# Attention values copied out by ScalarE, row sums in a ring bank, reciprocal on eight turned columns, the causal mask of the maximum added on VectorE

## The diff under test

PV banks are read out by a new step RAW, an ACT copy into attn_raw, planned right behind the last PV of a tile, and the next PV into that bank waits for this copy. SUM takes a ring bank of its own. DVE turns the sums in blocks of 32 by 32, takes the reciprocal of one column of each block (128x8), and turns that back, broadcast; the product reads attn_raw and these. The matmul that added the causal mask to the scores of step S is left out: where a chunk holds the diagonal, DVE adds the mask and takes the maximum in one instruction, which writes the sum back to the bank. The plan places SUM of tiles 0 to 4 one group of four blocks earlier, and moves steps at the end of a pass: scores of tile 2 now come behind the last SUM, ahead of the last Y. The ring's places are padded to a multiple of six in each plan, and the first six places of a pass wait for the bank's last user alone. The rotated projections have two slots, not four, and two tiles, not three, are projected early in the first pass. In the diff, ring_no + 1 is renamed ready_no throughout; those lines are left out, as is the making of the constants, where one float32 identity is dropped for a view of the other.

```diff
 STAGE_SLOTS = 4
+ROT_SLOTS = 2
 DIAG_SLOTS = 4
 GROUP = 4
 AHEAD = 6
 S_AHEAD = 3
-EARLY = 3
+EARLY = 2
 LEAD = 24
 
...
-                timed.append((GROUP * (g + 2) + 3.9, ("SUM", u)) if u < tiles - 1 else (end + 3.9, ("SUM", u)))
+                timed.append((GROUP * (g + 2 if u >= 5 else g + 1) + 3.9, ("SUM", u)) if u < tiles - 1 else (end + 3.9, ("SUM", u)))
                 if u < tiles - 1:
                     timed.append((GROUP * (g + 3) + 1.5, ("Y", u)))
             if which == "body":
                 for t in range(AHEAD):
                     proj = end - 32 + 4 * t if t < STAGE_SLOTS else end - 10 + 2 * (t - STAGE_SLOTS)
-                    turn = end - 11.5 + t if t < STAGE_SLOTS else end - 2 + t - STAGE_SLOTS
+                    turn = end - 11.5 + t if t < STAGE_SLOTS else end + 2 * (t - STAGE_SLOTS)
                     tile(t, proj, proj + 4.5, turn)
                 for u in range(S_AHEAD):
-                    scores(u, end - 7 + 2.6 * u, end - 4.6 + 2.6 * u)
+                    scores(u, *[(end - 7, end - 5), (end - 3.5, end - 1.5), (end + 5, end + 6)][u])
             timed.sort(key=lambda x: x[0])
             self.steps = []
             groups = end // GROUP
             for g in range(groups + 1):
                 top = GROUP * (g + 1) if g < groups else 1e9
-                mine = [s for at, s in timed if GROUP * g <= at < top and s[0] != "SUM"]
+                mine = [s for at, s in timed if GROUP * g <= at < top and s[0] != "SUM" and g < groups]
                 sums = [s for at, s in timed if GROUP * g <= at < top and s[0] == "SUM"]
                 n = min(GROUP, end - GROUP * g)
                 for i in range(n):
@@ -133,17 +134,20 @@
                         self.steps.append(("ACC", GROUP * g + i - 2))
                     self.steps += mine[len(mine) * i // n:len(mine) * (i + 1) // n]
                 if n <= 0:
-                    self.steps += [("ACC", i) for i in range(end - 2, end)]
-                    self.steps += mine
+                    self.steps += [("ACC", i) for i in range(end - 2, end)] + [s for at, s in timed if end <= at < end + 1]
                 if g >= 1:
                     for i in range(GROUP * (g - 1), min(GROUP * g, end)):
                         u, j = self.blocks[i]
-                        if j == 0 and u >= 2 and ("SUM", u - 2) not in self.steps:
-                            self.steps.append(("SUM", u - 2))
                         self.steps.append(("PV", i))
+                        if j == u:
+                            self.steps.append(("RAW", u))
                         if which == "body" and i == self.start[tiles - 1] + AHEAD - 1:
                             self.steps.append(("MOVE",))
-                self.steps += [s for s in sums if s not in self.steps]
+                if g == groups:
+                    self.steps += [s for at, s in timed if end + 1 <= at < end + 4.5]
+                    self.steps += [s for at, s in timed if end + 4.5 <= at]
+                else:
+                    self.steps += sums
             if which == "last":
                 at = self.steps.index(("ST", end - 2 * GROUP))
                 self.steps[at:at] = [("LN", 0)]
...
 
+    def occupant(self, e):
+
+
+        back = e - RING
+        while self.places[back] is None:
+            back -= RING
+        engine, n = self.emptied[self.places[back]]
+        return engine, n - self.n_emptied[engine]
+
     def chunks(self, u):
 
...
                         t, i = s[1], plan.tile_no[s[1]]
                         pool.wait_ge(rope_mul, count("tile2", 2 * i + 2))
-                        pool.wait_ge(stage_hi, count("tile2", 2 * max(i - STAGE_SLOTS + 1, 0)))
-                        nc.gpsimd.tensor_tensor(rotated[:, t % STAGE_SLOTS, :], rope_a[:, :], rope_b[:, :], ALU.add).then_inc(rot_ready, 1)
+                        pool.wait_ge(stage_hi, count("tile2", 2 * (i - ROT_SLOTS + 1) if i >= ROT_SLOTS else 0))
+                        pool.wait_ge(stage_lo, count("tile3", 3 * (i - ROT_SLOTS + 1) if i >= ROT_SLOTS else 0))
+                        nc.gpsimd.tensor_tensor(rotated[:, t % ROT_SLOTS, :], rope_a[:, :], rope_b[:, :], ALU.add).then_inc(rot_ready, 1)
                     elif s[0] == "PART":
 
                         t = s[1]
                         pool.wait_ge(stage_hi, count("tile2", 2 * plan.tile_no[t] + 2))
...
                         pool.wait_ge(exp_done, count("block", i + 1))
                         if j == 1:
-                            pool.wait_ge(sum_ready, count("unit", u - 1))
+                            pool.wait_ge(ring_ready, count("ring", plan.ready_no["SUM", u - 2] if u >= 2 else 0))
...
                                        ).then_inc(ring_emptied["act"], 1)
+                    elif s[0] == "RAW":
+                        u = s[1]
+                        act.wait_ge(pv_done, count("block", plan.start[u + 1]))
+                        act.wait_ge(attn_ready, count("unit", u - 1))
+                        nc.scalar.copy(attn_raw[:, u % 2, :], attn_bank[u % 2][:, 0:PAIRS * P]).then_inc(attn_raw_ready, 1)
                     elif s[0] == "LNT":
...
 
                         _, u, h, c = s
                         src = ring_bank[plan.bank(s)][:, 0:plan.width(u, c)]
-                        dve.wait_ge(ring_ready, count("ring", plan.ring_no[s] + 1))
-                        if plan.chunks(u) == 1:
-                            nc.vector.tensor_reduce(neg_max[:, u % DIAG_SLOTS, h:h + 1], src, AX_X, ALU.max,
-                                                    negate=True).then_inc(ring_emptied["dve"], 1)
+                        dve.wait_ge(ring_ready, count("ring", plan.ready_no[s]))
+                        cell = chunk_max[:, u % 2, h, c:c + 1]
+                        if c < plan.chunks(u) - 1:
+                            nc.vector.tensor_reduce(cell, src, AX_X, ALU.max).then_inc(ring_emptied["dve"], 1)
                         else:
-                            nc.vector.tensor_reduce(chunk_max[:, u % 2, h, c:c + 1], src, AX_X, ALU.max).then_inc(ring_emptied["dve"], 1)
+                            dve.sem_inc(ln_step)
+                            nc.vector.tensor_tensor_reduce(src, src, causal[:, CHUNK - plan.width(u, c):CHUNK], 1.0, MASKED,
+                                                           ALU.add, ALU.max, cell).then_inc(ring_emptied["dve"], 1)
                     elif s[0] == "D":
 
                         u = s[1]
                         slot, n = u % DIAG_SLOTS, plan.chunks(u)
                         dve.wait_ge(ring_emptied["dve"], count("dve", plan.emptied["S", u, G - 1, n - 1][1]))
-                        if n > 1:
-                            nc.vector.tensor_reduce(neg_max[:, slot, :], chunk_max[:, u % 2, :, 0:n], AX_X, ALU.max,
-                                                    negate=True).then_inc(neg_done, 1)
-                            dve.wait_ge(neg_done, count("multi", plan.multi_no[u] + 1))
+                        nc.vector.tensor_reduce(neg_max[:, slot, :], chunk_max[:, u % 2, :, 0:n], AX_X, ALU.max,
+                                                negate=True).then_inc(neg_done, 1)
+                        dve.wait_ge(neg_done, count("diag", plan.diag_no[u] + 1))
                         old = plan.start[(u - DIAG_SLOTS) % TILES + 1] - 1
-                        dve.wait_ge(ring_ready, count("ring", plan.ring_no["ST", old] + 1 if plan.blocks and u != S_AHEAD else 0))
-                        nc.vector.tensor_tensor(diag[:, slot, :, :], ident[:, :].unsqueeze(1).broadcast_to([P, G, P]),
+                        dve.wait_ge(ring_ready, count("ring", plan.ready_no["ST", old] if plan.blocks and u != S_AHEAD else 0))
+                        nc.vector.tensor_tensor(diag[:, slot, :, :], ident.unsqueeze(1).broadcast_to([P, G, P]),
                                                 neg_max[:, slot, :].unsqueeze(2).broadcast_to([P, G, P]), ALU.mult).then_inc(diag_ready, 1)
                     elif s[0] == "SUM":
 
                         u = s[1]
-                        dve.wait_ge(sum_ready, count("unit", u + 1))
                         dve.wait_ge(attn_ready, count("unit", u))
-                        nc.vector.reciprocal(recipT[:, :], attn_bank[u % 2][:, PAIRS * P:2 * PAIRS * P]).then_inc(recip_done, 1)
-                        dve.wait_ge(recip_done, count("unit", u + 1))
-                        dve.wait_ge(pv_done, count("block", plan.start[u + 1]))
-                        dve.wait_ge(ring_ready, count("ring", plan.ring_no["Y", u - 2] + 1 if u >= 2 else 0))
-                        nc.vector.tensor_tensor(attnT[:, u % 2, :], attn_bank[u % 2][:, 0:PAIRS * P], recipT[:, :],
+                        dve.wait_ge(ring_ready, count("ring", plan.ready_no[s]))
+                        nc.vector.transpose(recipT[:, :], ring_bank[plan.bank(s)][:, 0:PAIRS * P]).then_inc(ring_emptied["dve"], 1)
+                        dve.wait_ge(ring_emptied["dve"], count("dve", plan.emptied[s][1]))
```

(62 more changed lines are left out.)

31 lines of the change are left out of this document (15 added, 16 removed).

## The program it belongs to

```python
x = x + 0.5 * ffn(layernorm(x))        # w_down @ (silu(gate) * up), hidden size 768, integer weights / 127
x = x + attention(layernorm(x))
x = x + 0.5 * ffn(layernorm(x))

# attention, with rope on q and k
scores = einsum('bkgqd,bkpd->bkgqp', qg, k) * D ** -0.5
scores = where(causal, scores, -1e30)
probs = softmax(scores, axis=-1)
out = einsum('bkgqp,bkpd->bkgqd', probs, v)
return out.transpose(0, 2, 1, 3).reshape(b, s, H * D) @ Wo
```

## Where the time went without the edit

| what | value |
|---|---|
| time, median of 3 runs | 2687.36 us (2680.89 to 2696.07) |
| profiled execution, its own time | 2685.95 us |
| its span in the profile | 2684.1 us |
| mean granted TensorE clock | 0.962 |
| PE busy | 2470.4 us (92%), 13604 matmuls |
| DVE busy | 1512.6 us (56%) |
| ACT busy | 992.3 us (37%) |
| POOL busy | 1682.7 us (63%) |

### Its profile

One profiled execution on the slowest core, in us unless ns is written; L12 is line 12 of the kernel. 1 busy time (PEld: TensorE's weight loads), 2 busy tenths in 40 slices (PEclk: granted clock), 3 DMA queues, 4 the chain that ended last, 5 costly groups with the idle time before them and its releaser, 6 DMA issues.

```text
span 2684.1 us, 49155 instructions
## 1 busy us (share of the span) xinstructions
PE 2470.4 (92%) x13604; PEld 1717.2 (64%) x13604; DVE 1512.6 (56%) x2618; ACT 992.3 (37%) x2003; POOL 1682.7 (63%) x1620
## 2 busy tenths in 40 slices
PE   7889997999889998999988899979998999889988
PEld 6656664666566665666866566646665666556667
DVE  5656645655455645664555666456645665456544
ACT  4423342333333332333433333423343333333333
POOL 5437784677567774676434477836774677657764
PEclk9989998999999998999988999989998999999989
DMA  4000000000000000000100000000000000000000
GB/s 122 1 1 1 1 1 2 1 1 1 2 1 1 1 1 1 2 1 1 47 18 1 1 1 1 2 2 2 1 1 2 1 1 1 1 1 1 1 1 32
DMA packets 11660, 17.83 MB, mean 7 GB/s; under 512 B 496, under 2 KB 10224, under 8 KB 11376
## 3 DMA queue, kind: packets, MB, share of 16 engines
q1 hardware_dynamic: 8448, 8.39, 1.0%
q0 software_dynamic: 1088, 3.67, 0.5%
q10 hardware_dynamic: 1840, 2.36, 0.3%
HBM read 10.22 MB, written 4.19 MB: 5 GB/s over the span
## 4 chain that ended last, share of the span: by engine, by line
PE 75%; issue 11%; DVE 7%; POOL 6%; DVEq 0%; ACT 0%; POOLq 0%; ACTq 0%
PE bank L963 18%; PE bank L948 18%; PE bank L946 11%; PE bank L934 9%; PE bank L909 7%; DVE recipT L767 5%; PE bank L982 5%; POOL split L451 3%; PE bank L974 2%; PE bank L920 2%; DVE attnT L771 1%; PE bank L937 1%; POOL work L493 1%; PE bank L951 1%; PE bank L868 1%
## 5 line engine op out<-in xcount | busy, mean ns | idle before, releaser
L493 POOL TENSOR_TENSOR work<-work 128x512 f32<-128x512 f32 x960 | 1244.0, 1297 | 318.0 <-PE bank L974 205.7
L602 ACT ACTIVATE work<-bank 128x512 f32<-128x512 f32 x1088 | 650.2, 599 | 1149.1 <-PE bank L948 555.6
L748 DVE TENSOR_REDUCE chunk_max<-bank 128x1 f32<-128x512 f32 (+2 forms) x1152 | 678.2, 619 | 399.9 <-PE bank L934 296.7
L948 PE MATMUL bank<-split 128*128 128x512 f32 x2176 | 692.1, 400 | 0.0
L963 PE MATMUL bank<-work,values 128*64 128x256 f32 x4352 | 544.2, 390 | 84.1 <-DVE attnT L771 84.1
L946 PE MATMUL bank<-diag,ones_r 128*128 128x512 f32 x1088 | 518.1, 476 | 19.2 <-issue 12.3
L948 PEld LDWEIGHTS bank<-split 128*128 128x128 f32 x2176 | 418.7, 192 | 69.3
L934 PE MATMUL bank<-split 128*128 128x512 f32 (+2 forms) x1280 | 460.7, 403 | 0.2
L963 PEld LDWEIGHTS bank<-work,values 128*64 128x64 f32 x4352 | 288.3, 138 | 265.2 <-issue 135.6
L469 POOL TENSOR_TENSOR rotated<-rope_a,rope_b 128x320 f32<-128x320 f32 x128 | 111.4, 871 | 366.9 <-DVE rope_b L736 366.6
L767 DVE RECIPROCAL recipT<-bank 128x256 f32<-128x256 f32 x128 | 225.0, 1757 | 159.7 <-PE bank L974 158.5
(11 more groups left out here) (76 smaller groups left out, 2068.6 us busy)
## 6 DMA issues: line engine op xcount, KB each, us to landing
res<-in_L_attn_hidden_states SPq DMA_DIRECT2D x8, 512.0 KB, 3.7
out<-res SPq DMA_DIRECT2D x8, 512.0 KB, 2.9
wqkv<-in_L_attn_Wq POOLq DMA_DIRECT2D x2, 512.0 KB, 8.8
wout<-in_L_attn_Wo POOLq DMA_DIRECT2D x4, 256.0 KB, 11.2
work<-in_L_ffn_w_gate ACTq DMA_DIRECT2D x1, 768.0 KB, 4.9
work<-in_L_ffn_w_up ACTq DMA_DIRECT2D x1, 768.0 KB, 8.0
work<-in_L_ffn_w_down ACTq DMA_DIRECT2D x1, 768.0 KB, 11.9
cos_t<-rope_cos POOLq DMA_DIRECT2D x1, 512.0 KB, 13.9
```

What stands on the lines that cost most here:

```text
L493: nc.gpsimd.tensor_tensor(row_acc[:, u % 2, :], probsT[:, i % P_SLOTS, :], other, ALU.add).then_inc(added, 1)
L602: nc.scalar.activation(probsT[:, i % P_SLOTS, :], ring_bank[plan.bank(s)][:, :], ACT.Exp).then_inc(exp_done, 1)
L748: nc.vector.tensor_reduce(chunk_max[:, u % 2, h, c:c + 1], src, AX_X, ALU.max).then_inc(ring_emptied["dve"], 1)
L948: last = nc.tensor.matmul(sb_, keys[:, part, j * P:(j + 1) * P], queries[:, :, u * P:(u + 1) * P], start=False, stop=(part == 1 and j < u))
```

## Measured

Run time went down by 5.6%.

The changed kernel takes 2538.3 us, median of 4 runs (2537.56 to 2539.77), against 2689.38 us before (2680.89 to 2696.07, 4 runs): a ratio of 0.944, 95% interval 0.9412 to 0.9469. That is 151 us less.

The account below looks back on a forecast made before the run. TensorE was taken to set the end, busy 2470.4 of 2684.1 us. Terms of 84 + 25 + 20 + 25 = 154 us off 2687 gave 2533 us; predicted 2535 us, range 2475 to 2610.

Parts of the forecast that it names:

- Taking the bank's release off the chain: TensorE's waits before the values matmuls: ACT's copy frees the bank without sums, reciprocal and product; 84 us gone.
- The short reciprocal and scores before the last output: TensorE's waits before the output matmuls: reciprocal on 8 columns, scores between sums and last output; about 25 of 33 us go.
- The mask matmul at 0.04 us each: 512 mask matmuls leave TensorE, the next matmul starting 0.04 us after each: about 20 us, not 119.3 us.
- The clock, 25 us: Granted clock over the span: 102 us lost to its lower level; fewer stops give back a quarter, 25 us.
- The copy, at no cost to the chain: ACT copies the attention bank out after a tile's last values matmul; its 128 copies allowed for only in the range.
- The rival: DVE's 512 add-and-maximum instructions take twice the time, 317 us; half reaching TensorE loses the gain, about 2691 us; slower 0.08.

## Looking back

### Why the time fell by 151 us, and where the prediction's terms were off

The main cause is that TensorE no longer waits for DVE's product of reciprocals and attention values before a later tile's values matmul: 84.1 us in 32 waits before, none after. With the sums at their old places and the old wait put back the changed kernel takes 68 us more, the largest single part of the 151; the short reciprocal and the mask make up the rest. The change attacks this chain in three places (a copy that frees the bank, an earlier place for the sums, a shorter reciprocal), and the runs price them:

| kernel | us |
|---|---|
| before | 2689 |
| before, mask moved to DVE alone | 2653 |
| before, short reciprocal alone | 2628 |
| before, sums of tiles 1 to 4 earlier, alone | 2603 |
| changed, with neither early sums nor the wait on the copy | 2606 |
| changed, early sums but the old wait | 2546 |
| changed, copy but sums at their old places | 2511 |
| changed | 2538 |

From before to the fifth row, 83 us come from all that is left of the change there. Mask and short reciprocal give 35 and 60 us alone, so the remaining pieces (ring place of the sums, moved end of a pass, slots, padding) and the overlap of effects together bring nothing, or cost up to 12 us; they were not separated. The last 68 us are the wait (67.1 us in 32 waits at that point) with what the clock gives back, less what the early sums cost.

**Taking the bank's release off the chain: the size came true, the cause was only half named.** The prediction gave the whole 84 us to ACT's copy. The 84 us went, but with the wait for the product put back and the early sums kept, only 8 us returned: 8 waits of 15.8 us in all came back, and 10.4 us of another wait went. The prediction had read the 32 waits without asking where in the plan they arise: always where the sums stand right before the matmul that needs their product. Moving three of four of them, without any copy, gave 87 us. The copy alone does it too: with it and the sums at their old places no such wait is left, and it is worth 95 us. Each of the two means suffices for most of the wait.

**What was missing: the price of the early sums.** Next to the copy they do harm. The changed kernel with the sums at their old places takes 2511 us, 27 us less than the change. Two waits of PE before score blocks arise once in each pass, 10.4 and 12.5 us in all. For the first, the sums of tiles 0 and 1 are neighbours: DVE is held for 4.5 us (152.74 to 157.2 us in the first pass) by two chains in a row, the scores' banks are not read, and PE stops. For the second, the early product of tile 2 needs the buffer that the output matmul of tile 0 has still to read: DVE stands idle for 3.12 us and what it owes PE is late. With the old places 22.9 us of PE's idle time before score blocks disappear. No term of the sum stood for this.

**The short reciprocal and scores before the last output, 25 of the 33 us before the output matmuls: mis-sized, both ways.** Those waits fell from 32.7 to 14.8 us, 18 instead of 25. Of these 18, 15.5 came with the short reciprocal alone. The moved end of a pass mostly shifted a wait: where a pass runs into the next, the output matmul waits 0.32 us instead of 2.58, but the sums' matmul ahead of it waits 3.5 us for GpSimd's addition instead of 1.65, in all 23.8 instead of 12.7 us. The two rows together fell by only 7 us. The moved end was not run alone.

The reciprocal itself was worth more than such a share. With the long one put back the changed kernel is 56 us slower, and the short one alone on the kernel before saves 60 us, though part of that is 18.9 us of the same 84. In the changed kernel with the long reciprocal the output matmuls wait 48.7 us, and the ring bank that holds the sums stays occupied for 1.76 us, for which score blocks wait 17.4 us where they waited 10.4 us for a maximum.

**The mask matmul at 0.04 us each, 20 us: too small.** The start of the next matmul is only part of the price: the matmul behind a mask was longer too, and without the masks the 1088 matmuls that open a score block were busy 496.6 us instead of 518.1. Moved alone the mask gave 35 us, put back it cost 28, so 0.055 to 0.07 us each. The 119.3 us of busy time was rightly not taken.

**The clock, 25 us: about right.** Lost to the lower level were (1 - 0.962) x 2684 = 102 us before and (1 - 0.972) x 2538 = 71 us after, 31 us less (at most, as PE stands idle in some of that time). The reason given, fewer stops, is borne out: with three sums in each pass moved and nothing else changed the loss fell from 102 to 70 us. After two stops of 2.6 us the old kernel ran 5 us at a granted clock of 0.51, the level of 1.2 GHz, with PE fully busy, so a wait taken away gives back more than itself: 67.1 us of waits taken away by the copy (with the sums at their old places) saved 95 us, of which about 18 are the clock.

**The copy, at no cost to the chain: missed.** The product now reads both operands from SBUF, and its 128 instructions take 94.8 us instead of 54.4, as the last section shows. The sum had no term for this; the range allowed for 128 copies on ACT.

**The rival, an add-and-maximum that takes twice as long: not so.** It takes 561 ns where the plain maximum takes 552, plus 139 ns for a read of the accumulator. It did cost something: with the mask alone moved PE stood idle 18.8 us longer, and was still faster by 35 us. The Trainium skill's page "VectorE: DVE Perf Modes", section "Two Vector instructions with no wait between them", says that an operation that also writes out its accumulator is two instructions, the main one and an accumulator read; this trace agrees, with 512 of each.

That the sum of 154 us met the measured 151 is partly luck, as errors cancelled. It took 109 us of waits and 45 us of work and clock. In the profiles PE's idle time fell by only 61.2 us, since new waits came, and its busy time by 85.1 us (about 4 of them missing records). The reciprocal and the mask were worth more than given, and the early sums took back 27 us that nobody had counted.

### What to carry to other kernels

Before a wait is given to a mechanism, count it and ask where in the order it arises: 32 equal waits of a full chain's length mean that producer and consumer stand side by side, and one moved step may do what a new buffer does. Two remedies for the same wait don't add, and the second may cost: try each one without the other. Work set early on an in-order engine is also work set in front of somebody else, so spread such chains instead of placing them side by side, and check that every buffer they write is free by then.

### What the runs showed of the hardware

The product of 128x256 on VectorE took 423 to 427 ns in all 128 cases when one operand came from PSUM, in the kernel before and with the short reciprocal alone. With both operands in SBUF it took 741 ns on average, 424 to 1492. Of these 128, the 60 that started while GpSimd ran nothing took 424 to 426 ns; of the 68 that started while a GpSimd instruction ran, 62 took 639 ns or more. Two GpSimd additions beside two products (start us, duration us):

```profile
154.15 1.53 POOL L508 TENSOR_TENSOR work<-work 128x512 f32<-128x512 f32 x1
...
155.65 1.28 POOL L508 TENSOR_TENSOR work<-work 128x512 f32<-128x512 f32 x1
```

The product at 154.11, between two additions, took 0.43 us, and the addition behind it was lengthened to 1.53 us. The product at 156.02 came during the second addition, which ended at 156.92, and lasted until 157.20, 1.18 us. The Trainium skill's page "SBUF — State Buffer", section "SBUF: two separate sides", says that VectorE and GpSimd share a port pair under an exclusive lock, which a VectorE operation with two SBUF inputs needs beside a GpSimd operation that reads SBUF: whichever starts first has it for its whole instruction. These times agree.

A matmul of 128 bf16 columns inside an accumulation cost 0.055 to 0.07 us of the kernel's time, 28 to 35 us for 512, net of the VectorE work that replaced it, though the next one starts 0.04 us behind it and the busy rows show 233 ns each.
